# Softplus's sum by an accumulating DMA in place of a GpSimd addition

**Profiler page.** One profiled execution on the slowest core, in us unless ns is written; L12 is line 12 of the kernel. 1 busy time (PEld: TensorE's weight loads), 2 busy tenths in 40 slices (PEclk: granted clock), 3 DMA queues, 4 the chain that ended last, 5 costly groups with the idle time before them and its releaser, 6 DMA issues. The chain is left out here.

```text
span 3348.4 us, 43761 instructions
## 1 busy us (share of the span) xinstructions
PE 2954.6 (88%) x10960; PEld 1830.5 (55%) x10960; DVE 2777.0 (83%) x2242; ACT 2227.5 (67%) x5704; POOL 2848.8 (85%) x1776
## 2 busy tenths in 40 slices
PE   6888888899899899888888888888888876799998
PEld 4555555555555555555555555555555543466665
DVE  2999999999999999999999999999999997822222
ACT  4777777777777777777777777777777764022222
POOL 3999999999999999999999999999999995733333
PEclk7999999999999999999999999999999999899999
DMA  5333333333333333333333333333333334011111
GB/s 175 113 115 118 124 127 127 127 127 119 116 118 126 127 127 127 127 127 125 116 117 122 127 118 118 117 126 127 124 120 127 119 117 123 15 47 57 55 56 43
DMA packets 63397, 375.23 MB, mean 112 GB/s; under 512 B 8790, under 2 KB 33936, under 8 KB 46544
## 3 DMA queue, kind: packets, MB, share of 16 engines
q1 hardware_dynamic: 54736, 351.26, 31.1%
q0 software_dynamic: 8512, 22.42, 2.2%
HBM read 342.98 MB, written 30.68 MB: 112 GB/s over the span
## 5 line engine op out<-in xcount | busy, mean ns | idle before, releaser
L512 POOL TENSOR_TENSOR dbu_s<-rows_bc,du 128x822 f32<-128x822 f32 x1024 | 1805.8, 1793 | 2.4 <-DMA rows_bc<-bc_rows 2.4
L739 ACT ACTIVATE da_ps<-delta,a_neg 128x274 f32<-128x274 f32 x3072 | 1342.3, 479 | 415.9 <-DVE hc L1064 356.9
L1053 DVE TENSOR_TENSOR_SCAN da_ps<-da_ps,dbu_s 128x825 f32<-128x825 f32 x704 | 1316.3, 1870 | 121.1 <-ACT da_ps L739 119.0
L900 PE MATMUL y_ps<-hc,ident 128*128 128x512 f32 (+1 forms) x2816 | 1131.7, 524 | 252.6 <-DVE hc L1064 252.4
L900 PEld LDWEIGHTS y_ps<-hc,ident 128*128 128x128 f32 x2816 | 492.9, 189 | 757.8 <-issue 372.9
L1064 DVE TENSOR_TENSOR hc<-da_ps,rows_bc 128x822 f32<-128x822 f32 x704 | 714.5, 1015 | 75.0 <-DVE da_ps L1053 2.8
L523 POOL TENSOR_TENSOR hp<-dbu_s,rows_bc 128x822 f32<-128x822 f32 x320 | 571.1, 1785 | 71.3 <-DVE dbu_s L1053 60.7
L1053 DVE TENSOR_TENSOR_SCAN dbu_s<-da_ps,dbu_s 128x825 f32<-128x825 f32 x320 | 597.6, 1867 | 7.7 <-ACT da_ps L739 7.7
L895 PE MATMUL y_ps<-hp,ident 128*128 128x512 f32 (+1 forms) x1280 | 494.0, 508 | 0.0
L895 PEld LDWEIGHTS y_ps<-hp,ident 128*128 128x128 f32 x1280 | 242.5, 189 | 199.5 <-issue 153.5
L570 POOL DMA_INDIRECT out<-o_s,idx_u x76 | 75.0, 987 | 252.1 <-DVE o_s L1167 247.8
(11 more groups left out here) (145 smaller groups left out, 2868.3 us busy)
## 6 DMA issues: line engine op xcount, KB each, us to landing
rows_bc<-bc_rows SPq DMA_DIRECT2D x128, 2192.0 KB, 8.4
xt<-in_patches SPq DMA_DIRECT2D x32, 591.0 KB, 3.8
h<-h_s SPq DMA_DIRECT2D x32, 222.8 KB
xh<-h SPq DMA_DIRECT2D x32, 222.8 KB
rows_bc<-in_w SPq DMA_DIRECT2D x2, 3072.0 KB, 17.0
rows<-xh SPq DMA_DIRECT2D x32, 148.5 KB
rows<-xh SPq DMA_DIRECT2D x32, 147.0 KB
rows<-xh SPq DMA_DIRECT2D x32, 115.5 KB
```

The costliest lines, as they stand in the source:

```text
L512: gp.tensor_tensor(dbu_s[:, u % SLOTS, :, 1:LP], b_all[k][:, n:n + 1, :].to_broadcast([128, J, L]), du[:, k, :, :], ALU.mult).then_inc(dbu ...
L739: e = act.activation(da_ps[:, u % 2, LP * j + 1:LP * j + LP], delta[:, k, j, :], ACT.Exp, scale=a_neg[:, J * k + j, n:n + 1])
L900: mm = pe.matmul(y_ps[:, a:b], ident[:, :], hc[:, (dve_units(0, u) + 2 * ND * p) % RING, a:b], start=False, stop=last)
L1053: dve.tensor_tensor_scan(o, a, b, 0.0, ALU.mult, ALU.add).then_inc(scan_ok, 1)
```

**Timings so far.**

- time, median of 3 runs: 3350.35 us (3349.78 to 3351.73)
- time of the profiled execution: 3350.17 us
- its span in the profile: 3348.4 us
- TensorE busy: 2954.6 us (88%)
- GpSimd busy: 2848.8 us (85%)
- VectorE busy: 2777.0 us (83%)
- ScalarE busy: 2227.5 us (67%)
- DMA queue of GpSimd's issues, share of 16 engines' span: 2.2%
- one batch in the middle of the scan stage (from one addition for the first direction, at 1498.40 us, to the next, at 1584.51 us): 86.1 us
- all that VectorE waited for, 200 to 2700 us: 87.9 us in four kinds: ScalarE (two), TensorE, itself

**Task.**

```python
def direction(u, xw, dtw, dtb, Alog, D):          # u: 32 x 274 x 384, one call for each direction
    x_dbl = u @ xw.T
    dt_in, Bp, Cp = split(x_dbl, [48, 64], axis=-1)
    delta = softplus(dt_in @ dtw.T + dtb)
    A = -exp(Alog)
    # step by step over the 274 tokens, for 384 channels x 16 states:
    #   h = h * exp(delta * A) + (delta * u) * Bp
    #   y = sum over states (h * Cp)
    return selective_scan(u, delta, A, Bp, Cp, D)
```

**Change tried.**

`delta` gets four buffers, two directions for each of two batches in turn. ScalarE writes relu(v) straight into `delta`, and GpSimd issues a DMA that adds `absx` to it in place. The product `du` is split off and waits for the DMA. The issue stands behind unit 20's and unit 28's `times_b`; the products are at unit 22 and at unit 1 of the next batch. ScalarE's waits follow: `absx` is free when the DMA has landed. To make room, a buffer of zeros and one of squares are gone, and other tiles serve in their place.

```diff
@@ -48,7 +48,6 @@
...
         ident = sb(top, "ident", [128, 128])
-        zero_s = sb(top, "zero_s", [128, D])
         lg = sb(top, "lg", [128, NT, E])
...
@@ -115,7 +113,7 @@
...
         relx = sb(s2, "relx", [128, J, L])
-        delta = sb(s2, "delta", [128, 2, J, L])
+        delta = sb(s2, "delta", [128, 4, J, L])
         du = sb(s2, "du", [128, 2, J, L])
...
@@ -265,7 +263,8 @@
...
         AHEAD_OF = {"s": -2, "l": -2, "o": -1, "z": 0, "x": 1, "dt": 1, "bc": 1, "p": 1, "e": 2, "t": 2}
-        SG_AT, SILU_AT, GATE_AT, DELTA0_AT, DELTA1_AT = (5, 6, 7, 8), 10, 0, 20, 0
+        SG_AT, SILU_AT, GATE_AT, DELTA0_AT, DU0_AT = (5, 6, 7, 8), 10, 0, 20, 22
+        DELTA1_AT, DU1_AT = 28, 1
         SOFT_AT = {17: (0, 0), 18: (0, 1), 25: (1, 0), 26: (1, 1)}
...
@@ -378,9 +377,9 @@
...
             def fill_pads():
-                sp.wait_ge(consts, 1)
+                sp.wait_ge(clear1, 6)
                 for a in range(2):
-                    sp.dma_start(xh_d[T:T + 128, D * a:D * a + D], zero_s[:, :]).then_inc(pad_out, 16)
+                    sp.dma_start(xh_d[T:T + 128, D * a:D * a + D], lg[:, :, :].rearrange("p t e -> p (t e)")[:, 0:D]).then_inc(pad_out, 16)
                 sp.dma_start(rb_s[:, :], router_b).then_inc(wr_in, 16)
...
@@ -478,16 +476,16 @@
             gp.wait_ge(set2, SET2)
             gp.memset(dbu_s[:, :, :, 0:1], 0.0).then_inc(pads, 1)
 
-            def delta_du(i, k):
-                gp.wait_ge(sp_ln, 2 * i + k + 1)
-                if not is_first(i):
-                    gp.wait_ge(da_ok, UN * (i - 1) + NS * k + NS)
-                gp.tensor_tensor(delta[:, k, :, :], relx[:, :, :], absx[:, :, :], ALU.add).then_inc(delta_ok, 1)
-                gp.wait_ge(delta_ok, 2 * i + k + 1)
+            def add_ln(i, k, p):
+
+                gp.dma_start(delta[:, 2 * p + k, :, :], absx[:, :, :], accum_op=ALU.add).then_inc(delta_ok, 16)
+
+            def times_delta(i, k, p):
+                gp.wait_ge(delta_ok, 32 * i + 16 * k + 16)
                 gp.wait_ge(u_ok, i + 1)
                 if not is_first(i):
                     gp.wait_ge(dbu_ok, UN * (i - 1) + NS * k + NS)
-                gp.tensor_tensor(du[:, k, :, :], delta[:, k, :, :], u_s[:, :, :], ALU.mult).then_inc(du_ok, 1)
+                gp.tensor_tensor(du[:, k, :, :], delta[:, 2 * p + k, :, :], u_s[:, :, :], ALU.mult).then_inc(du_ok, 1)
 
             def times_sigmoid(i):
 
...
@@ -525,19 +523,27 @@
 
             def body(i, p, g):
                 for u in range(UN):
-                    if u == DELTA1_AT:
-                        delta_du(i, 1)
+                    if u == DU1_AT:
+                        times_delta(i, 1, p)
                     if u == SILU_AT and not is_last(i):
                         times_sigmoid(i + 1)
-                    if u == DELTA0_AT and not is_last(i):
-                        delta_du(i + 1, 0)
+                    if u == DU0_AT and not is_last(i):
+                        times_delta(i + 1, 0, 1 - p)
+                    if u in (DELTA0_AT, DELTA1_AT) and not is_last(i):
+                        gp.wait_ge(sp_ln, 2 * i + 3 + (u == DELTA1_AT))
                     if is_unit(i, u + AHEAD):
                         times_b(*unit_at(i, u + AHEAD))
+                    if u in (DELTA0_AT, DELTA1_AT) and not is_last(i):
+                        add_ln(i + 1, int(u == DELTA1_AT), 1 - p)
                     if u and on_pool(u - 1):
                         times_c(i, u - 1)
 
             times_sigmoid(0)
-            delta_du(0, 0)
+            gp.wait_ge(sp_ln, 1)
+            add_ln(0, 0, 0)
+            times_delta(0, 0, 0)
+            gp.wait_ge(sp_ln, 2)
+            add_ln(0, 1, 0)
             gp.wait_ge(pads, 2)
             for u in range(AHEAD):
                 times_b(0, u)
...
@@ -596,7 +602,7 @@
...
                     if j == 0 and not is_first(b):
-                        act.wait_ge(delta_ok, 2 * b)
+                        act.wait_ge(u_ok, b)
                     act.activation(relx[:, j, :], m[:, 0:L], ACT.Identity, bias=dwb[:, j:j + 1]).then_inc(misc_free, 1)
...
@@ -605,6 +611,7 @@
...
                 elif kind == "l":
+                    act.wait_ge(pad_out, 32)
                     act.activation(lg[0:R0, bass.ds(3 * b, 3), :], m[0:R0, 0:3 * E].rearrange("p (t e) -> p t e", e=E),
...
@@ -628,10 +635,10 @@
                     if j == 0 and k == 0:
                         act.wait_ge(u_ok, b + 1)
                     elif j == 0:
-                        act.wait_ge(delta_ok, 2 * b + 1)
+                        act.wait_ge(delta_ok, 32 * b + 16)
                     c = dtb[:, J * k + j:J * k + j + 1]
                     act.activation(absx[:, j, :], m[:, 0:L], ACT.Abs, bias=c).then_inc(sp_exp, 1)
-                    act.activation(relx[:, j, :], m[:, 0:L], ACT.Relu, bias=c).then_inc(misc_free, 1)
+                    act.activation(delta[:, 2 * p + k, j, :], m[:, 0:L], ACT.Relu, bias=c).then_inc(misc_free, 1)
 
             def norm1(b, a, z, e_last):
 
...
@@ -680,7 +687,7 @@
...
                         act.wait_ge(ln2, c + 1)
-                        act.activation(junk[0:ROWS[t], t, :], xh[p][0:ROWS[t], t, D:2 * D], ACT.Square,
+                        act.activation(xh[p][0:ROWS[t], t, 0:D], xh[p][0:ROWS[t], t, D:2 * D], ACT.Square,
                                        bias=mean[0:ROWS[t], t:t + 1], accum_out=lst2[0:ROWS[t], 2, t:t + 1]).then_inc(ln2, 1)
...
@@ -713,6 +720,8 @@
...
                     act.wait_ge(misc_free, x_last + 1)
+                    if not is_first(b):
+                        act.wait_ge(delta_ok, 32 * b)
                     act.activation(absx[:, :, :], relx[:, :, :], ACT.Relu, bias=c_sat[:, :]).then_inc(sg_exp, 1)
...
@@ -724,11 +733,11 @@
...
 
-            def exps(i, u):
+            def exps(i, u, p):
 
...
                 if n == 0:
-                    act.wait_ge(delta_ok, 2 * i + k + 1)
+                    act.wait_ge(delta_ok, 32 * i + 16 * k + 16)
                 if is_unit(i, u - 2):
...
@@ -736,14 +745,14 @@
                     else:
                         act.wait_ge(hc_full, dve_units(j, v) + 1)
                 for j in range(J):
-                    e = act.activation(da_ps[:, u % 2, LP * j + 1:LP * j + LP], delta[:, k, j, :], ACT.Exp,
+                    e = act.activation(da_ps[:, u % 2, LP * j + 1:LP * j + LP], delta[:, 2 * p + k, j, :], ACT.Exp,
                                        scale=a_neg[:, J * k + j, n:n + 1])
                 e.then_inc(da_ok, 1)
 
             def body(i, p, g):
                 for u in range(UN):
                     if is_unit(i, u + 1):
-                        exps(*unit_at(i, u + 1))
+                        exps(*unit_at(i, u + 1), (p + (u + 1) // UN) % 2)
                     for n, kind, j, k in uses_at(i, u - 1):
                         b = AHEAD_OF[kind]
                         take(number(i, n), bank(i, n, p), kind, j, k, i + b, (p + b) % 2)
```

More of the change, by code:

```diff
@@ L85, in early_fusion_kernel @@
         rw_s = sb(s2c, "rw_s", [DH, 2, E])
-        junk = sb(s2c, "junk", [R0, 3, D])
         lst2 = sb(s2c, "lst2", [R0, 6, 3])
@@ L252, in early_fusion_kernel @@
         SET2 = 14
-        CONSTS = 12
+        CONSTS = 11
         ROUTE_HOT = 7
@@ L455, in _ @@
         def _(gp):
-            gp.memset(zero_s[:, :], 0.0).then_inc(consts, 1)
             gp.memset(ident[:, :], 0.0).then_inc(gp_set, 1)
@@ L773, in _ @@
             act.wait_ge(pads, 2)
-            exps(0, 0)
+            exps(0, 0, 0)
             all_batches(act, body)
```

**Outcome.** Change in run time: +1.0%.

The changed kernel takes 3385.55 us (3384.39 to 3387.01), the kernel before 3351.04 us beside it: a ratio of 1.0104, 95% interval 1.0086 to 1.0121. That is 34.5 us or 1.04% slower. The profiled execution spans 3384.3 us, 35.9 us more than before.

What follows compares the result with a forecast made beforehand. The prediction took VectorE to set the pace in the scan stage. GpSimd's freed time counted as nothing, the sum's landing just fitted and the start cost about 3 us once: likeliest 3352 us, range 3342 to 3386.

Steps and rivals of the forecast that it cites:

- VectorE sets the pace and GpSimd's freed time is worth nothing: Scan stage: VectorE idles 3.0 us per batch, none for GpSimd, so GpSimd's freed 1.9 us per batch gains nothing.
- The path by which it could go wrong: Each batch: a sum landing over 7.5 us after issue delays ScalarE's second-direction absx, then its exponentials, and VectorE waits.
- The time to landing: Each batch: the accumulating DMA of 411 KB, meeting the end of a 2.2 MB load, lands after 5 to 7 us.
- likeliest case: Whole kernel: the sum lands in time, no real change, 3352 us; chance of staying within 0.2% 0.49.
- case for slower: Scan stage: DMA lands only after 9 us, VectorE loses 1.5 us in each of 31 batches, 3400 us; slower 0.33.
- The start: Start of the kernel: two landings in place of additions lie in the open, about 3 us more, once.
- The chances: Whole kernel: faster by over 0.2% 0.18, within 0.2% 0.49, slower by over 0.2% 0.33.

**Why the prediction was right in its path and wrong in its sizes.**

**The main cause.** The kernel became 34.5 us slower because the DMA that makes softplus's sum lands late behind the loads of B and C, and ScalarE must wait for that landing before it can overwrite the one buffer of |v|. With the loads put behind the sum, and the DMA otherwise the same, it landed after 4.0 us in place of 8.5 and the kernel took 3353.8 us. With the second direction's |v| in a buffer of its own, and the landing as late as ever, it took 3352.4 us. Either step alone gives back nearly all. With GpSimd adding again in the new places it took 3351.0 us, so nothing else of the change has a cost that shows.

**VectorE sets the pace and GpSimd's freed time is worth nothing: right.** Before, VectorE waited 3.0 us per batch and never for GpSimd. With the addition taken from GpSimd and ScalarE's second |v| in a buffer of its own, so that the late landing is in nobody's way, the time is still that of before, at a ratio of 0.9997 to 1.0016. GpSimd even stood still for 4.0 us per batch there, and it cost nothing.

**The path by which it could go wrong: right, with its threshold.** The prediction had worked out that the sum may land up to 7.5 us after its issue before ScalarE's exponentials come late: 0.48 us of idle time, 0.35 us by which the exponentials ended early, and the way to ScalarE's next write of |v|. Plain copies, which landed after 7.4 us in the median and 7.7 us at most in the batches, left VectorE's waits as before (69.0 us for the exponentials). The accumulating DMA made VectorE wait 0.56 to 1.08 us more in the 29 batches where it landed after 8.3 to 8.7 us, and not at all in the two where it landed after 7.0 and 6.2 us. In the 29 batches the landing less the wait is 7.6 to 7.7 us: that is the threshold, close to the 7.5 that were worked out.

**The time to landing: the step that failed.** The prediction put it at 5 to 7 us, an estimate that "just fits", and said that the sum "meets the end of a 2.2 MB load". It meets nearly the whole of it. The trace of before shows when that load is issued:

```profile
1583.61 0.34 SPq L409 DMA_DIRECT2D rows_bc<-bc_rows  x1
```

That is 2.8 us ahead of 1586.4 us, where the prediction put the sum's issue, and such a load took 8.4 us to land. Measured, the sum took 8.5 us in the median of the batches, and 4.0 to 4.2 us with no load beside it. Two things make it late: the load (a plain copy goes from 2.7 to 7.4 us) and the addition (4.1 us against 2.7 alone, 8.5 against 7.4 behind a load). Without either of them the batches lose nothing. Over the scan stage the term is 25.5 us, where the prediction's likeliest case had 0 and its case for slower, a landing after 9 us, had 47.

The trace of the changed kernel shows how the load keeps the sum back. In one batch the sum was issued at 1524.41 us. The first line below is what the 16 DMA engines began from then to 1529.90 us, the other two what they began in the 2.9 us after that (queue: packets, MB, share of the engines' time; q1, the hardware queue, has the load, and q0, the software queue, the sum):

```profile
q1 hardware_dynamic: 96, 1.68, 91.1%
...
q0 software_dynamic: 144, 0.42, 75.0%
q1 hardware_dynamic: 16, 0.00, 0.8%
```

None of the sum's 144 packets begins before the load's last packet of data has begun, and in the other batches at most 21 of them do. So the sum hardly shares the engines with the load ahead of it; it waits for nearly all of it, where the prediction had it meet only the end.

By the Trainium skill, page "DMA: Bandwidth & Descriptors", section "Anatomy of one DMA — SWDGE (gpsimd) path", a DMA of this path takes about 2.0 us and its bytes over 436 GB/s, an estimate of 3.0 us for these 411 KB. The trace has 2.7 us for the plain copy with no load beside it, so it agrees. For an accumulating one that sum is too low: 4.1 us here. The same page of the Trainium skill, section "Queues, rings and completion order", says that each DMA engine goes round its queues packet by packet. The batch above shows no such turns. At the start the changed kernel does: none of the first sum's packets begins until 58.0 us, while the load of B finishes, but 120 of them begin in the 6.5 us after that, in which 2.1 MB of the load of C begin too. Why a load that is already under way makes the sum wait and does not take turns with it stays open.

**The start: right in kind, four times too small.** The prediction had "about 3 us more, once", for two landings with nothing to hide them. It was 11.4 us, from a first scan at 71.12 us to one at 82.48. The first sum was issued 2.4 us behind the loads of B and C, 4.4 MB, and landed after 13.3 us, about when the load of C did (15.8 us after its issue at 50.23). With those loads behind the sum the first scan began at 73.65 us: 2.5 us late, which is the predicted term. The term was sized as if no other transfer were under way.

**The forecast as a whole.** 11.4 us and 25.5 us are the measured 35.9 us of the spans, less about 1 us later on. The likeliest time, 3352 us, had next to nothing of either. That the measured 3385.55 us lies just inside the range of 3342 to 3386 is luck: no term of the prediction was summed to its upper end, and its one case for slower came to 3400. The chances, 0.33 for slower and 0.49 for no change, were the wrong way round for a landing that, by the prediction's own words, just fitted.

**What to carry to other kernels.**

Before a transfer replaces an instruction, look in the timeline for what else is on the DMA engines at the place where it will be issued: here a landing of 4 us became 8.5 behind one 2.2 MB load and 13 behind two. Then ask who waits for the landing, the reader of the result and also the writer of the source buffer. The reader had all the slack it needed, and the single source buffer cost 1%; a second buffer, or a later issue of the load, gave nearly all of it back.

**What the runs showed of the hardware that was not expected.**

Accumulating makes a DMA 1.4 us longer than a copy of the same 411 KB with no load beside it (4.1 against 2.7 us). The software queue's packets differ as well: 17,728 in the changed kernel and 13,632 with plain copies, with 8,512 before the change, so 144 and 80 packets for each of the 64 transfers. These packets took 6.3% and 4.1% of the 16 engines' span, with 2.2% before. By an estimate from these shares a sum keeps each engine busy for 2.2 us and a copy for 1.0 us, a difference about as large as the 1.0 to 1.4 us by which the sum lands later. How much of it is the number of packets and how much the addition itself, no run takes apart.

TensorE's granted clock fell after the new wait, in 24 batches of the changed kernel and in no batch of the kernel before. In one of them TensorE waits 2.37 us for ScalarE, until 1533.70 us; the stretches around it in the changed kernel (us of the stretch, busy us of PE, PEld (TensorE's weight loads), DVE, ACT and POOL, granted clock, DMA share, GB/s):

```profile
1532.00:1533.70 1.70, 0.00 (x1) 0.01 (x1) 1.70 (x2) 0.93 (x3) 0.88 (x1) 1.00 0.07 12
1533.70:1536.00 2.30, 2.30 (x5) 1.11 (x6) 1.67 (x2) 2.30 (x7) 2.30 (x2) 0.81 0.00 0
1536.00:1539.00 3.00, 3.00 (x7) 1.63 (x6) 2.90 (x3) 2.64 (x8) 3.00 (x3) 0.58 0.00 0
1539.00:1542.00 3.00, 2.54 (x8) 1.09 (x7) 2.90 (x3) 2.23 (x5) 3.00 (x3) 1.00 0.00 0
```

A mean clock of 0.58 is close to the lower of the two levels, 1.2 of 2.4 GHz, and four matmuls take 2.54 us in place of 1.54. It is no cause of the loss that shows: in these microseconds VectorE's only wait is the 0.63 us for ScalarE, and between 200 and 2700 us it waits for TensorE no longer than before, 8.8 us in 29 times.
